# Two-layer attention kernel: in the second layer, four value items ahead of the first scores, then values, transposes, scores in each of four steps

**Profile.** One profiled execution on the slowest core, in us unless ns is written; L12 is line 12 of the kernel. 1 busy time (PEld: TensorE's weight loads), 2 busy tenths in 40 slices (PEclk: granted clock), 3 DMA queues, 4 the chain that ended last, 5 costly groups with the idle time before them and its releaser, 6 DMA issues. The chain is left out here.

```text
span 2807.0 us, 37022 instructions
## 1 busy us (share of the span) xinstructions
PE 2678.4 (95%) x11776; PEld 1897.8 (68%) x11776; DVE 1849.5 (66%) x2574; ACT 944.6 (34%) x1163; POOL 1071.3 (38%) x453
## 2 busy tenths in 40 slices
PE   6999999999999999999999999999979999999999
PEld 5665766676576657666755766576548888888887
DVE  5688379648846883796488468837966655566555
ACT  2343144224413431442244134314433332333223
POOL 0486078318804860683188048607830000000000
PEclk9999999999999999999999999999989999999999
DMA  4562444255235624452553356244442223222232
GB/s 142 162 143 83 150 118 116 84 180 133 71 120 158 143 82 144 121 121 84 180 124 80 111 168 143 83 151 126 108 158 63 78 73 101 76 77 78 71 101 75
DMA packets 141086, 321.34 MB, mean 114 GB/s; under 512 B 22544, under 2 KB 23184, under 8 KB 140944
## 3 DMA queue, kind: packets, MB, share of 16 engines
q1 hardware_dynamic: 136848, 319.18, 39.8%
q10 hardware_dynamic: 4096, 0.27, 0.1%
HBM read 178.60 MB, written 100.66 MB: 99 GB/s over the span
## 5 line engine op out<-in xcount | busy, mean ns | idle before, releaser
L267 POOL TENSOR_TENSOR acc<-acc,pt 128x1024 f32<-128x1024 f32 x384 | 913.2, 2378 | 30.1
L446 DVE TENSOR_REDUCE half_max<-ps 128x1 f32<-128x512 f32 x1024 | 700.6, 690 | 121.0 <-PE ps L571 114.2
L297 ACT ACTIVATE pt<-ps 128x1024 f32<-128x1024 f32 x512 | 523.1, 1026 | 414.3 <-PE ps L588 414.3
L267 POOL TENSOR_TENSOR acc<-pt 128x1024 f32<-128x1024 f32 x64 | 153.4, 2397 | 941.5 <-ACT pt L297 941.5
L607 PE MATMUL ps<-pt,v_sb 128*64 128x512 f32 x2048 | 451.1, 593 | 0.0
L571 PE MATMUL ps<-k_st,q_hh 128*128 128x512 f32 x1024 | 403.9, 403 | 31.1 <-DVE half_max L446 16.7
L587 PE MATMUL ps<-q_hh,k_st 128*128 128x512 f32 x1024 | 410.3, 401 | 11.7 <-DMA q_lx<-shift_t 7.3
L588 PE MATMUL ps<-q_lx,k_hx 65*128 65x512 f32 x1024 | 406.4, 397 | 0.0
L607 PEld LDWEIGHTS ps<-pt,v_sb 128*64 128x64 f32 x2048 | 145.7, 137 | 289.2 <-issue 267.9
L557 PE MATMUL ps<-ho,wqkv_hi 128*128 128x512 f32 x1024 | 321.1, 395 | 0.0
L571 PEld LDWEIGHTS ps<-k_st,q_hh 128*128 128x128 f32 x1024 | 191.3, 187 | 131.3 <-issue 38.9
(11 more groups left out here) (104 smaller groups left out, 3219.4 us busy)
## 6 DMA issues: line engine op xcount, KB each, us to landing
q_hh<-q_hi_scratch SPq DMA_DIRECT2D x128, 256.0 KB, 6.0
ho<-o_stage SPq DMA_DIRECT2D x128, 256.0 KB, 3.5
xb<-x SPq DMA_DIRECT2D x36, 512.0 KB, 6.9
x_res<-x_scratch SPq DMA_DIRECT2D x66, 256.0 KB, 3.1
q_hi_scratch<-pt SPq DMA_DIRECT2D x64, 256.0 KB, 2.1
q_lo_scratch<-pt SPq DMA_DIRECT2D x64, 256.0 KB, 2.4
k_hi_scratch<-pt SPq DMA_DIRECT2D x64, 256.0 KB, 3.1
k_lo_scratch<-pt SPq DMA_DIRECT2D x64, 256.0 KB, 3.4
```

The source lines that it names most:

```text
L267: nc.gpsimd.tensor_tensor(sums, pt[:, 0, :] if j == 1 else sums, pt[:, j, :], ALU.add).then_inc(acc_done, 1)
L297: nc.scalar.activation(pt[:, t, :], ps[:, bank:bank + 2, :].rearrange("p a n -> p (a n)"), ACT.Exp).then_inc(exp_done, 1)
L446: nc.vector.tensor_reduce(half_max[:, t, half:half + 1], ps[:, half, :], AX_X, ALU.max, negate=True).then_inc(max_done, 1)
```

**Timings so far.**

- median time: 2802.6 us (2801.91 to 2804.29, 3 runs)
- profiled execution: 2808.77 us, span 2807.0 us
- TensorE matmul (PE) busy: 2678.4 us, 95%
- VectorE (DVE) busy: 1849.5 us, 66%
- ScalarE (ACT) busy: 944.6 us, 34%
- GpSimd (POOL) busy: 1071.3 us, 38%

**Reference program.**

```python
def _L1_conv_ref(x, Wq, bq, Wk, bk, Wv, bv, gamma):
    b, c, h, w = x.shape            # 8, 512, 32, 32
    n = h * w                       # 1024
    xf = x.reshape(b, c, n)
    q = jnp.einsum('dc,bcn->bnd', Wq, xf) + bq
    k = jnp.einsum('dc,bcn->bdn', Wk, xf) + bk[:, None]
    scores = jnp.einsum('bnd,bdm->bnm', q, k)
    atten = jax.nn.softmax(scores, axis=-1)
    v = jnp.einsum('dc,bcn->bdn', Wv, xf) + bv[:, None]
    res = jnp.einsum('bcj,bij->bci', v, atten)
    return res.reshape(b, c, h, w) * gamma + x
```

**Modification.** The order of the calls changes on ScalarE, VectorE and TensorE; no operation is added or removed. TensorE computes value items 0 to 3 before `scores(0)` and `scores(1)`, and each of the steps 0 to 3 has the order `values(t + 4)`, `transposes(t)`, `scores(t + 2)`. ScalarE and VectorE take their parts in a matching order: `exp(0)` and `exp(1)` come ahead of the steps, and step t has `v_hi(t + 4)`, `probs_hi(t)`, `exp(t + 2)` on ScalarE and `v_biased(t + 4)`, `probs_lo(t)`, `v_lo(t + 4)`, `row_max(t + 2)` on VectorE.

```diff
                     v_hi(b, 2)
+                    v_hi(b, 3)
                     exp(b, 0)
+                    exp(b, 1)
                     for t in range(UNIT):
+                        v_hi(b, t + 4)
                         probs_hi(b, t)
-                        v_hi(b, t + 3)
-                        exp(b, t + 1)
-                    v_hi(b, V_ITEMS - 1)
+                        exp(b, t + 2)
                     bc_copy(b, 0)
                     for t in range(UNIT, L1_STEPS):
-                        if t < LAST:
+                        if UNIT < t < LAST:
                             exp(b, t + 1)
...
                     v_lo(b, 1)
+                    v_biased(b, 3)
+                    v_lo(b, 2)
                     row_max(b, 0)
-                    v_lo(b, 2)
+                    v_lo(b, 3)
+                    row_max(b, 1)
                     for t in range(UNIT):
-                        v_biased(b, t + 3)
-                        if t == 0:
-                            row_max(b, 1)
+                        v_biased(b, t + 4)
                         probs_lo(b, t)
                         if t == UNIT - 1:
                             inverse_sums(b, 0)
-                        v_lo(b, t + 3)
-                        if t < UNIT - 1:
-                            row_max(b, t + 2)
-                    v_biased(b, V_ITEMS - 1)
-                    v_lo(b, V_ITEMS - 1)
-                    row_max(b, UNIT + 1)
+                        v_lo(b, t + 4)
+                        row_max(b, t + 2)
...
                     values(b, 2)
+                    values(b, 3)
                     pe.wait_ge(consts_in, 64)
                     pe.wait_ge(stacked, b * 96 + 96)
                     scores(b, 0)
-                    values(b, 3)
                     scores(b, 1)
                     for t in range(UNIT):
+                        values(b, t + 4)
                         transposes(b, t)
-                        if t < UNIT - 1:
-                            scores(b, t + 2)
-                        values(b, t + 4)
-                    scores(b, UNIT + 1)
+                        scores(b, t + 2)
                     outputs(b, 0, range(KT // 2))
```

**Effect.** Change in run time: +1.0%.

The changed kernel takes 2831.6 us (median of four runs, 2827.93 to 2838.78). Against the kernel before the ratio is 1.010, with a 95% interval of 1.0083 to 1.0118: it is slower by 1.0%.

A forecast was written before the change was run, and what follows sets the result against it. TensorE was taken to set the second layer's time before, the ScalarE-VectorE chain to hold it up after. Waits of 28.5 us less 8 us gain gave +20.5 us, hence 2823 us, range 2812 to 2831.

The forecast's parts named there:

- the forecast of slower: Whole kernel: slower by over 0.2%, chance 0.89, at a predicted 2823 us.
- The gain: TensorE, second layer: a fourth value item ahead of step 0's scores removes waits for copied keys, about 8 us gained.
- the restarts: TensorE: quicker restart after key waits lifts 7.2 us to about 8; restart after outputs' wait lifts 3.4 to 3.6.
- The loop: ScalarE and VectorE, each step: chain from one row maximum to the next takes about 5.4 us, against TensorE's 4.53.
- The path: Counted from first scores: probs_lo(3) starts near 22.8 us, scores(5) ends about 20.0; outputs waits about 3.4 us per batch.
- the sum: Second layer, eight batches: outputs' waits of 28.5 us less 8 us of gain make +20.5 us.
- The other side: Second layer: ScalarE and VectorE keep up, only copied-key waits go, 2795 us; faster by over 0.2% had chance 0.06.

**Why the forecast of slower was right and its size too small.**

**The main cause.** The change makes each step's exponential (`exp`, on ScalarE) wait for the row maximum of the same step (`row_max`, on VectorE), and it puts ScalarE's copies of the next value item and of the transposed probabilities (`v_hi`, `probs_hi`) behind that exponential. VectorE's `probs_lo`, `v_lo` and next `row_max` stand behind these copies. This closes a loop through both engines of 5.30 us a turn, while TensorE needs about 4.55 us a step. After four steps `outputs`, the matmuls of values with probabilities, waits 3.2 us for `probs_lo` in each of the eight batches, 25.5 us in all. With two pairs of calls swapped (`probs_hi` ahead of `v_hi`, `row_max` ahead of `v_lo`), which shortens the loop to 4.2 us and leaves TensorE's order as changed, the wait is gone, a batch takes 86.60 us and not 89.8, and the kernel takes 2797.19 us, 0.45% less than the kernel before timed beside it. With only the `v_hi` call moved behind `probs_hi` a turn was 4.78 us, the wait 1.2 us and the time that of the kernel before (ratio 0.9996). The wait follows the length of the loop.

**The gain was right.** The prediction said that a fourth value item, 2.73 us long, would cover the wait of the first scores for the copied keys (7.2 us in all), worth about 8 us with the restarts. That wait is no longer in the profile. In the kernel with the opened loop a batch takes 86.60 us, 0.6 to 1.2 us less than each batch before, and each time within 0.1 us of what that batch had waited for the keys. So the gain is about the 7.2 us of the waits; nothing more for the restarts shows. But it can't be had by moving the fourth item alone: with that single move the first transposes waited 1.7 us for `exp(0)` in each batch, 13.2 us in all, and the time was unchanged (ratio 1.0001).

**The loop was right, slightly too long.** It was reckoned at 5.4 us a turn and the wait at 3.4 us a batch, 3.6 with the restart. Measured are 5.30 and 3.2. The path was right too: counted from the first scores of the third batch, the last `probs_lo` before `outputs` started at 22.55 us, where 22.8 was forecast, and the last scores ended at 20.2, where 20.0 was forecast. (Eight waits of 3.6 us make 28.8, not quite the forecast's 28.5.) Without the matmuls at a lower clock a batch grew from about 87.5 to 89.8 us.

**The step that failed is the sum: "28.5 us. Less 8 us of gain, the sum is +20.5 us".** It gives each wait about 0.2 us for the restart and holds no term for TensorE's clock behind the wait. After five of the eight waits the matmuls ran at 0.43 us from start to start where they normally take 0.23, which is the lower level of the granted clock, 1.2 GHz. The first twelve matmuls after the wait took 2.88 us in the third batch, where the clock stayed up, 4.44 in the fourth and 5.29 in the sixth. Four batches with slow matmuls took 91.3, 91.3, 91.4 and 92.3 us, where the two without slow matmuls took 89.8: 1.5 + 1.5 + 1.6 + 2.5 = 7.2 us (rounded after adding). The last batch, 98.24 us to the end against 96.56 with the wait filled, gives 1.7 more. Together that is 8.9 us.

From its first query matmul to the end the second layer took 713.5 us in the profile before and 741.2 after, 27.7 us more. (The whole spans differ by only 24.1 us, because the first layer, which the change doesn't touch, happened to be 3.6 us shorter in the execution after.) The waits of `outputs`, 25.5 us, and the clock, 8.9, less the waits for the keys that are gone, 7.2, make 27.2 us of these 27.7. Without the clock it would have been 18.8 us, somewhat less than the forecast's 20.5: the waits had been reckoned 3.0 us too long in all and the gain 0.8 us too large, and by luck that hid a part of the missing clock. With the clock the median came out 8.6 us above the forecast of 2823 us and just above the range, 2831.6 against 2831. The four runs lie between 2827.93 and 2838.78 us, so on which side of that edge the median fell was chance; the 8.6 us are about what the clock cost.

That these 8.9 us belong to the clock and not to the wait was tried by putting twelve throwaway matmuls where TensorE had waited. More was computed, outputs started only 0.07 us earlier in a batch, the slow matmuls were gone, and each batch from the second to the seventh took 89.69 to 89.74 us, as long as the changed kernel's batches without slow matmuls. The kernel took 2823.54 us: 0.55% above the kernel before (0.36 to 0.75%), where the change alone costs 1.0% (0.83 to 1.18%). The two were not timed side by side, so the difference of the whole times is rougher than that of the batches.

The Trainium skill, page "TensorE: Matmul & The Clock Gate", section "HAM oscillation — how this bites in real kernels", tells of a kernel in which TensorE's wait for a transfer drops its clock, so that the matmuls after the wait start cold. The trace agrees, here for a wait for VectorE, in five of eight cases. For 512 columns at the lower clock the same page of the Trainium skill gives 426.7 ns from start to start, in the section "Wait — 56ns, not 53.3ns?". The trace agrees: 0.43 us.

**The other side fell.** The prediction's strongest way to a faster kernel, that the two engines keep up and the time is 2795 us, didn't come about in the change. It came about when `v_hi` and `v_lo` were taken out of the loop: 2797.19 us, 0.45% below the kernel before, where 2795 us would have been 0.27% below it.

**What to carry to other kernels.**

When calls are reordered on several engines at once, follow one item from an engine back to that engine and add up what stands in the loop, in-order neighbours included; compare that turn with the pace of the engine that should set the time. Busy shares don't show it: here ScalarE was 33% and VectorE 65% busy over the whole kernel, and together they held TensorE up. Put the call that the other engine waits for first, and the independent one behind it, and allow for matmuls at the lower clock behind a wait of about 3 us on TensorE: here they added 1.5 to 2.5 us after five of eight such waits, and nothing after waits of up to 1.7 us.

**What the runs showed of the hardware that I had not expected.**

The granted clock fell at five of eight waits of 3.2 us on TensorE, and that cost 1.5 to 2.5 us each time, about half of the wait again or more. After the 23 waits of at most 1.7 us (seven of at most 1.3 before, eight of 1.2 with the `v_hi` call moved, eight of up to 1.7 with the fourth item moved) it never did. Why three of eight equal waits were not followed by slow matmuls these runs don't settle. The four runs of the changed kernel spread over 11 us. The mean granted clock was 0.982 in the two longest of them and 0.984 and 0.985 in the other two, but twenty runs of the kernel before spread over 18 us, so how much of the spread is the clock behind the waits stays open.
